# Other stage orders for three engines in a fused four-part attention and scan kernel

### Which function is being tuned?

```python
# part 1 (stages l0_*, near_*): windowed attention, 16 heads of 16, one key/value head, then a gate;
#   then attention of each token to the 3 neighbours of an index
out = attn * gate + query * (1.0 - gate)
x_hat = rms(out) * rms_w;  x1 = x_hat - mean(x_hat, axis=1)
x2 = x1 + near_attention(rmsnorm(x1) @ Wq.T, rmsnorm(ctx) @ Wk.T, rmsnorm(ctx) @ Wv.T, idx) @ Wo.T
# parts 2 and 3 (stages sa_*, ca_*): layer norm, 16 heads of 64, relative position bias
sim = (einsum('bhnd,bhmd->bhnm', q, k) + rel_pos_bias) * SCALE
xa = x2 + (softmax(sim) @ v) @ wo + bo           # part 2; part 3 gives x4 from xa in the same way
# part 4 (stages m_*): a state-space block, computed in matrix form, then cross attention (c3_*)
zxbcdt = rms(x4) @ in_proj_w                     # z, xBC, dt
xBC = silu(conv_b + causal_conv(xBC, 4 taps));  y = scan(dt, A, xBC) + D_skip * xh
x5 = x4 + rms(y * silu(z)) @ out_proj_w
out = x5 + softmax(q(ln(x5)) . k(ctx)) @ v(ctx) @ Wo
```

### What was edited?

Only the strings change, and only for the tensor engine (PE), the scalar engine (Activation) and GpSimd (Pool). The vector engine keeps its orders. No stage, wait or buffer is added or taken away.

```diff
 ORDER = {
-    "PE": "3132414314141323141323412431112144432143421312421414",
-    "Activation": "344341324314141323123114123142231422414",
+    "PE": "3131434312431241342312142113144432413424121312421414",
+    "Activation": "343413423414143121231141323412231422414",
     "DVE": "21124134114443423134343142414442241214141112314",
-    "Pool": "4322411441112",
+    "Pool": "2413441124112",
 }
 HEAD = {
-    "PE": "obooobobooboooobobobobooooboooobooobeeabbeabaaebaebeaecdeddadacdaedacecdcdeccdecececdecegigfihfgifghgihgifighfgifiihfffihgifgffhgihiihfhifif",
-    "Activation": "oooboobobobobobbobobaeebaaebeedaecadadeacaddccededcceccdcefgfgifghgfiifhigfighgifihigfighhfhihfif",
+    "PE": "oboooboboooboobbobooobboooooooobooobooeeabebabaabeaebecaededdadcaedadacdcecdcecdececdecegigfihfgigfhgighfgihfighifgiifffihgffihfgihiihfhifif",
+    "Activation": "oooooboobbbbboobobobabeeaabeeeedaacedacdaaddcceddecccecdcegffghifggiffihgfighigifighifhgihfihhfif",
-    "Pool": "oooboobobbaaebedadceeexdgfhifhffiiiih",
+    "Pool": "ooboboobobaabedadeeeecxifhdffifgihiih",
 }
 TAIL = {
-    "PE": "bdbadadbdabdcddddbdbacadbcdacdbacbdabacdbadacgaggagcfgacgfcafeifgfegfefgigfeieifieifeeeieeeifieieeihhjjhjhhjhjjhhhjjjhhjhjjhjhjhj",
-    "Activation": "baabadbdddaddbdadcabdcbacbdbcbdacgagcagcafgcfegfefigegefgfifeeiifeifeieiieiehhjhjjhjhhjjhjhjhjhjhj",
+    "PE": "bdbadadbdadbcdbdddabdcbadcadcbadcdababcddabcagaggfcgafgacgcfafgeifefgeigfgieifeiefifeeeieeeifieieeihhjhjjhhjjhhjhhjjhjhjhjjhjhhjj",
+    "Activation": "baabadddbdbadcdadadbdcbadcbcbdbcagaecgcfagfcaggffgieefgegifeieiffefieieiieeihhjhjhjjhhjjhjhjhjhhjj",
-    "Pool": "cdabdacdddaagcegfegeeihjhjhjhj",
+    "Pool": "cadcaddbddaagcfgeegeeihjhjhjhj",
 }
```

More of the change, by code:

```diff
@@ L119 @@
 ORDER = {
-    "PE": "3132414314323141323412431112144432143421421312421414",
-    "Activation": "344341324314141323123114123142231422414",
+    "PE": "3131434312431241342312142113144432413424121312421414",
+    "Activation": "343413423414143121231141323412231422414",
     "DVE": "21124134114443423134343142414442241214141112314",
-    "Pool": "4322411441112",
+    "Pool": "2413441124112",
 }
 HEAD = {
-    "PE": "obooobobooboooobobobobooooboooobooobeeabbeabaaebaebeaecdeddadacdaedacecdcdeccdecececdecegigfihfgifghgihgifighfgifiihfffihgifgffhgihiihfhifif",
-    "Activation": "oooboobobobobobbobobaeebaaebeedaecadadeacaddccededcceccdcefgfgifghgfiifhigfighgifihigfighhfhihfif",
+    "PE": "oboooboboooboobbobooobboooooooobooobeeabebabaabeaebecaededdadcaedadacdcecdcecdecececdecegigfihfgigfhgighfgihfighifgiifffihgffihfgihiihfhifif",
+    "Activation": "oooooboobbbbboobobobabeeaabeeeedaacedacdaaddcceddecccecdcegffghifggiffihgfighigifighifhgihfihhfif",
     "DVE": "oobooboobobbboooooooooobooooobooeaeabebbeaebbbeabddadaaddedacdeccecceceeeedecihifhgifiifhgffigfggfgffifhffifhhffihiifiiigihf",
-    "Pool": "oooboobobbaaebedadceeexdgfhifhffiiiih",
+    "Pool": "ooboboobobaabedadeeeecxifhdffifgihiih",
 }
 TAIL = {
-    "PE": "bdbadadbdabdcddddbdbacadbcdacdbacbdabacdbadacgaggagcfgacgfcafeifgfegfefgigfeieifieifeeeieeeifieieeihhjjhjhhjhjjhhhjjjhhjhjjhjhjhj",
-    "Activation": "baabadbdddaddbdadcabdcbacbdbcbdacgagcagcafgcfegfefigegefgfifeeiifeifeieiieiehhjhjjhjhhjjhjhjhjhjhj",
+    "PE": "bdbadadbdadbcdbdddabdcbadcadcbadcdababcddabcagaggfcgafgacgcfafgeifefgeigfgieifeiefifeeeieeeifieieeihhjhjjhhjhjjhhhjjhjhjhjjhjhhjj",
+    "Activation": "baabadddbdbadcdadadbdcbadcbcbdbcagaecgcfagfcaggffgieefgegifeieiffefieieiieeihhjhjhjjhhjjhjhjhjhhjj",
     "DVE": "cddbcadadddaaadbbadcabdbdaabdacddadaaccdggacagbaggcgfaegfefeeffegefieieeieeeeieieifeehijhjhhhjhjjhjhjhjhjhjhhjjjhhjjhjhj",
-    "Pool": "cdabdacdddaagcegfegeeihjhjhjhj",
+    "Pool": "cadcaddbddaagcfgeegeeihjhjhjhj",
 }
```

### What did one profiled run look like?

The page is one execution under the profiler, slowest core; times in us unless marked ns, Lnnn a source line. Parts: engine busy times, 40 slices in busy tenths (PEclk is TensorE's granted clock), DMA queues, the critical chain, the costliest instruction groups (busy, mean ns, idle before and its releaser), DMA issues.

```text
span 1284.9 us, 27988 instructions
## 1 busy us (share of the span) xinstructions
PE 1225.8 (95%) x9644; PEld 988.3 (77%) x9644; DVE 883.1 (69%) x3414; ACT 770.2 (60%) x2658; POOL 332.6 (26%) x750
## 2 busy tenths in 40 slices
PE   5899899999999999999999999999999999999887
PEld 3568687788788787788788788878878787788665
DVE  4674667687686768678686867768676876836464
ACT  3447457565766756576775757576575655655533
POOL 2111441312314141222314131231414123112150
PEclk9899899999999999999999999999999999999899
DMA  7730001001010100001010100101010010000000
GB/s 219 290 120 13 34 2 43 13 11 44 0 49 4 49 4 25 28 8 45 0 49 4 44 9 8 45 0 49 4 49 4 16 37 34 5 6 1 9 1 13
DMA packets 28620, 44.67 MB, mean 35 GB/s; under 512 B 4716, under 2 KB 20620, under 8 KB 28056
## 3 DMA queue, kind: packets, MB, share of 16 engines
q1 hardware_dynamic: 26264, 31.42, 7.4%
q0 software_dynamic: 2304, 12.58, 2.7%
HBM read 37.64 MB, written 6.35 MB: 34 GB/s over the span
## 4 chain that ended last, share of the span: by engine, by line
PE 89%; DVE 5%; ACT 2%; issue 1%; DMA 1%; POOL 1%; SPq 0%; DVEq 0%; POOLq 0%
PE psum L574 57%; PE psum L568 11%; PE psum L759 5%; PE psum L782 4%; PE psum L625 3%; PE psum L821 2%; PE psum L876 1%; PE psum L836 1%; PE psum L647 1%; PE psum L916 1%; PE psum L677 1%; ACT A L938 1%; PE psum L891 1%; DVE A L1175 1%; ACT A L930 0%
## 5 line engine op out<-in xcount | busy, mean ns | idle before, releaser
L938 ACT ACTIVATE A<-A,small_ 128x128 f32<-128x128 f32 x640 | 248.5, 396 | 49.6 <-DVE small_ L1175 49.6
L930 ACT ACTIVATE A<-psum 128x512 f32<-128x512 f32 (+2 forms) x231 | 155.7, 700 | 173.7 <-PE psum L568 152.9
L568 PE MATMUL psum<-cst,A 128*128 128x128 f32 x888 | 131.5, 281 | 20.8 <-DVE A L1287 6.9
L568 PEld LDWEIGHTS psum<-cst,A 128*128 128x128 f32 x888 | 101.9, 143 | 43.8 <-issue 14.5
L938 ACT ACTIVATION_READ_ACCUMULATOR A<-A,small_ 128x1 f32 x640 | 125.0, 195 | 0.0
L1501 POOL TENSOR_SCALAR small_<-small_ 128x1 f32<-128x1 f32 x96 | 22.6, 236 | 370.1 <-DVE small_ L1189 203.7
L1175 DVE CUSTOM_DVE_ANT_0 A<-psum,cst 128x128 f32<-128x128 f32 x256 | 56.7, 287 | 66.6 <-PE psum L625 66.4
L1175 DVE CUSTOM_DVE_ANT_0 A<-psum,bias 128x128 f32<-128x128 f32 x264 | 58.4, 287 | 63.3 <-PE psum L759 63.3
L1185 DVE TENSOR_TENSOR A<-A,small_ 128x1024 f32<-128x1024 f32 x80 | 98.3, 1229 | 2.7
L938 ACT ACTIVATE sa_p<-sa_p,small_ 128x128 f32<-128x128 f32 x248 | 96.1, 398 | 4.3 <-DVE small_ L1175 4.3
L1366 DVE SCALAR_TENSOR_TENSOR A<-psum,half_cw,A 128x127 f32<-128x127 f32 (+2 forms) x270 | 70.7, 344 | 32.0 <-ACT A L1062 32.0
(11 more groups left out here) (314 smaller groups left out, 2886.8 us busy)
## 6 DMA issues: line engine op xcount, KB each, us to landing
kv_rows<-A SPq DMA_DIRECT2D x16, 256.0 KB
IN<-in_tokT SPq DMA_DIRECT2D x15, 256.0 KB, 2.6
A<-bias_rows SPq DMA_DIRECT2D x1, 2048.0 KB, 10.0
Wsakv<-in_wsa_kv SPq DMA_DIRECT2D x1, 2048.0 KB, 11.6
Wcakv<-in_wca_kv SPq DMA_DIRECT2D x1, 2048.0 KB, 12.8
ctx_end<-in_tokT SPq DMA_DIRECT2D x16, 128.0 KB, 2.2
out<-x_out SPq DMA_DIRECT2D x16, 128.0 KB, 1.7
IN<-in_ctx SPq DMA_DIRECT2D x15, 128.0 KB, 2.0
```

The lines of the kernel that those rows point to most:

```text
L568: mm = pe.transpose(out[:, c * P:(c + 1) * P], src[:, c * P:(c + 1) * P], ident)
L930: return act.activation(out, in_, ACT.Copy)
L938: ins = act.activation(p[:, h * T:(h + 1) * T], p[:, h * T:(h + 1) * T], ACT.Exp, scale=-1.0, bias=sm(part, "nm", w * HU + h, w * HU + h + 1),
```

### How long did it take before?

| | before |
|---|---|
| time, median of 3 runs | 1284.43 us (1281.44 to 1286.72) |
| span of the profiled execution | 1284.9 us |
| TensorE busy (PE) | 1225.8 us, 95% |
| VectorE busy (DVE) | 883.1 us, 69% |
| ScalarE busy (ACT) | 770.2 us, 60% |
| GpSimd busy (POOL) | 332.6 us, 26% |
| chain that ended last, by engine | PE 89%, DVE 5%, ACT 2% |
| mean granted TensorE clock | 0.985 |

### What was predicted before the run?

TensorE was taken to bound the kernel, so rounds could not get shorter. About +3 us in the loop, -1.7 at the output buffer and -3 from other permutations at the ends made about -2 us: 1282 us, range 1265 to 1298.

### Did it help?

The kernel now needs 0.96% more time.

The change made the kernel slower: 1296.49 us (median, 1295.39 to 1298.73) against 1284.45 us, a ratio of 1.0096 with a 95% interval of 1.0075 to 1.0117. The range of the prediction ended at 1298, but its likeliest case was 2 us faster than before.

What follows compares the result with a forecast made beforehand.

Steps and rivals of the forecast that it cites:

- The range of the prediction: Whole kernel: the time was to lie between 1265 and 1298 us.
- likeliest case: Whole kernel: 1282 us, about 2 us less than before; faster by over 0.5% had a chance of 0.37.
- TensorE bounds the loop at the full clock: Loop: TensorE is busy 76.98 of 77 us, so eleven rounds can only stay the same or gain waits.
- The loop gains 0.3 us a round: Loop, at `m_xbc` closer behind `m_dtz`: a new wait of 0 to 0.6 us per round, about +3 us over 11.
- The wait of 1.71 us for the output buffer: End: the last sequence but one stores sooner, so this wait can go, counted as -1.7 us.
- The other permutations at the ends: Filling and draining: many short waits touched, some 3 us given back, guessed as a tenth of the idle time there.
- The strongest way to the other side: Loop: ScalarE reaches the gate late, `m_xbc` waits 1 us every round, the ends gain nothing; 1295 us.

### Why was the prediction wrong?

The main cause of the loss is in the opening: ScalarE's new order puts the second sequence's two softmaxes behind stages of the first sequence, while VectorE's unchanged order still normalises the second sequence's probabilities ahead of the first sequence's `attn0` (which takes over TensorE's product of that sequence's attention). The first late softmax made TensorE wait 4.01 us for VectorE ahead of `kv1`, the first sequence's next keys and values; ScalarE, behind them, stood idle for 6.03 us before it began the second; VectorE waited 8.49 us for that one, with the input of `attn0` there for the last 2.9 us. `attn0` started at 52.00 us instead of 42.23, and the first result left 12.96 us later (the store issued at 252.51 instead of 239.55). Moving only these two softmaxes in the kernel before cost 7.3 us (1293.08 against 1285.76); putting only them back in the changed kernel gave 8.8 us back (1296.49 to 1287.69); putting back all orders of the filling gave 1279.26 us.

- *TensorE bounds the loop at the full clock, so a round can't get shorter.* A round went from 73.53 to 73.75 us. The statement that order can't make TensorE's work cheaper was not quite right: with the new order its busy time in the eleven rounds fell from 808.59 to 805.45 us with the same 6575 instructions, and idle time rose by 5.5 us; the net was 2.4 us. What makes the busy time smaller was not tried; since ends of matmuls are modelled, a part of it can be waiting that counted as busy before.
- *The loop gains 0.3 us a round, +3 us in all, at `m_xbc`.* The size was right (+2.4 us in the trace, both in the whole change and with the loop's orders alone), the place was wrong. VectorE's gate (`m_sz`), which `m_xbc` needs, ended 1.6 us behind `m_dtz` before and was taken to do so after; it ended 1.36 us behind it (707.88 less 704.49 + 2.03), 0.14 us before `m_xbc` started. Before, ScalarE's tanh started 0.30 us after `m_dtz`'s end, behind a small exponential (L1053) that had waited for VectorE; after, it started 0.04 us behind it. The softmax and the copies that now stand ahead of the gate on ScalarE were done in time. The wait that did appear is 0.44 us a round at `hat3` (transposes of part 4), a stage that the new order moved by a single place, ahead of two small transposes of part 1. The prediction had looked at `m_xbc` alone. As a time, the loop's orders alone measured +0.8 us with an interval of -0.6 to +2.2 us (0.9995 to 1.0017 of 1285.76).
- *The wait of 1.71 us for the output buffer goes, and with it 1.7 us.* The wait went, the time did not. In the new order of the end, the last sequence's two stages follow each other with no other work between, and TensorE waits 0.50 us for ScalarE inside them; the last two results are 2.64 us apart instead of 2.25.
- *The other permutations at the ends give back some 3 us.* This is the step that failed. It was a share of the idle time, not a reading of the orders, and the share was miscounted too: TensorE idled 58.8 us in filling and draining together, of which 3 us are a twentieth and not a tenth. The filling cost 12.96 us instead of giving anything; 8.95 us of it went when only the two softmaxes of the second sequence were put back. The draining did give 4.5 us in the trace, 3.6 of them by its first store (96.20 us at a granted clock of 1.00, instead of 99.76 at 0.98; with the loop's orders alone, and the draining as before, this stretch took 98.08 at 1.00, so 1.9 us stay at equal clock). From the twelfth store to the end, the four traces with the new draining orders took 227.0 to 232.0 us, the three with the old ones 234.4 to 236.5.
- *The strongest way to the other side: 1295 us, by a wait of 1 us in every round.* The time was near by luck, for another reason: the loop gained 0.2 us a round, and the ends, which were to gain nothing there, cost 8.4 us in the trace.

What would have shown it beforehand: the strings of VectorE are the same in both kernels, so every stage whose producer moved later in another string, relative to VectorE's fixed order, is a possible new wait. In the opening there are few such stages. In the trace before, VectorE already waited 4.87 us for ScalarE's softmax just ahead of `attn0`, and it came to `attn0` 0.04 us after TensorE's product was complete (42.19 us); so there was no room for this softmax to come later.

That an engine can't take a ready stage past one that waits is also what the Trainium skill says, in the page "PSUM — Partial Sum Buffer", section "Engine vs sequencer instructions": the queues of ScalarE, VectorE and GpSimd are strict first-in, first-out. The trace agrees: `attn0`'s input was complete at 47.68 us and VectorE started it at 52.00, straight behind the row that had waited.

What stays open: how the 4.4 us divide that are left in the filling when only the two softmaxes are put back (first store at 243.56 us, against 239.15 with all orders of the filling put back). With the opening of all three engines put back the first store is as early as before (239.54 us against 239.55), so they lie in the opening. With the softmaxes alone put back the rows point to TensorE, which starts the first sequence's gate at 50.39 us, 6.84 us later than before, behind transposes of the second sequence; TensorE's and GpSimd's openings were not tried by themselves.

### What carries over to other kernels?

When each engine has a fixed order, a new order on one engine has to be read against the unchanged orders of the others: look for a stage that moved later than the place at which another engine, still in its old order, blocks on it. Check the opening of a pipeline first, since there the second item's work stands directly in front of the first item's, and what is lost there is not made up in a loop that has no idle time. A wait that exists already in the profile before (here 4.87 us of VectorE for a softmax), with the next stage's input ready as it ends, marks a place that has no room.

### What did the runs show of the hardware?

The same draining, with the same orders on all engines, took 227.0 us from the twelfth store to the end with the whole filling put back and 231.3 us with only the opening put back (228.8 with the two softmaxes alone put back, 232.0 with the whole change). The granted clock in its last two stretches, from the thirteenth to the fourteenth store and from there to the end, was 1.00 and 0.97 in the one, 0.95 and 0.95 in the other, that is, in the latter a larger share of the time was spent below the full 2.4 GHz; TensorE's idle time in those two stretches together was the same (20.20 and 20.25 us: the first column less PE), its busy time 4.2 us longer. So some 4 us of a time here can hang on the clock at the end and not on an order. Over all runs of these two kernels the mean clock lay between 0.988 and 0.996 with the one and between 0.986 and 0.992 with the other, which overlap; whether the filling, which ended some 800 us earlier, bears on it, or it differs from run to run or from chip to chip (the two ran on different chips, with the kernel before at 1285.76 and 1285.85 us), stays open.
